# Attention scores and performer features computed two units at a time in two 64-row tiles of TensorE

### Which function is being tuned?

```python
# masked cross attention (the second one is the same without biases and mask)
scores = jnp.einsum('bnlh,bnph->bnlp', qm, km) / np.sqrt(HEAD_DIM)
scores = jnp.where(mask, scores, MASK_FILL)
attn = jax.nn.softmax(scores, axis=-1)
out = jnp.einsum('bnlp,bnph->bnlh', attn, vm)

# performer features, u is q or k of (b, heads, rows, 16), omega (64, 16)
def _phi(u, omega):
    proj = jnp.einsum('bhsk,mk->bhsm', u, omega)
    sq = 0.5 * jnp.sum(u * u, axis=-1, keepdims=True)
    stab = jnp.max(proj, axis=-1, keepdims=True)
    return jnp.exp(proj - sq - stab) / jnp.sqrt(M) + 1e-6
```

### What was edited?

The score and feature units are issued in pairs. Each unit of a pair takes 64 of the 128 rows: unit i of a pair uses the four heads in rows 64i to 64i+63 of a chunk of queries and keys. The block-diagonal keys shrink to four heads per chunk (128 rows by 4x128 columns). Each unit's 512 columns are written as two products of 256 columns, and the products of the two units alternate, each unit in its own bank. A pair waits for both of its banks. In the performer a unit's eight heads now are four of each chunk, so the later steps pick pairs of heads by `pair_of`, and VectorE's offset addition reads its squares in two strided pieces. The self attention's scores are as before.

```diff
+ROWS = UH * HD
...
+        KH = HH if own else UH
+        kbd = sb("kbd", [P, KB, KH, KC])
...
-                pool.tensor_tensor(kbd[:, j % KB, :, :], bc(kT[:, c, t, :][:, None, :], [P, HH, KC]),
+                pool.tensor_tensor(kbd[:, j % KB, :, :], bc(kT[:, c, t, :][:, None, :], [P, KH, KC]),
                                    table, ALU.mult).then_inc(ready.sem, 1)
...
-                        pe.matmul(bank[:, :], onesb[:, :], bc(fill[:, t, :, :], [P, UH, S]), start=True, stop=False)
-                        mm = pe.matmul(bank[:, :], qT[:, c, t * S:(t + 1) * S], keys, start=False, stop=True)
-                    else:
-                        mm = pe.matmul(bank[:, :], qT[:, c, t * S:(t + 1) * S], keys, start=True, stop=True)
...
+                def scores_pair(u):
+
+                    t, c = u // 4, u % 4 // 2
+                    pair = (u, u + 1)
+                    for w in pair:
+                        pe.wait_ge(wide.drained(w), wide.free(r, w))
...
+                    tile = [slice(i * ROWS, (i + 1) * ROWS) for i in range(2)]
+                    if kind == "masked":
+                        for w, rows_of in zip(pair, tile):
+                            pe.matmul(wide.bank(w)[:, :], onesb[rows_of, :], bc(fill[rows_of, t, :, :], [ROWS, UH, S]),
+                                      start=True, stop=False, skip_group_check=True)
+                    for part in range(2):
+                        for w, rows_of in zip(pair, tile):
+                            mm = pe.matmul(wide.bank(w)[:, part * 2 * S:(part + 1) * 2 * S], qT[rows_of, c, t * S:(t + 1) * S],
+                                           kbd[rows_of, (u // 2) % KB, 2 * part:2 * part + 2, :],
+                                           start=(kind != "masked" and part == 0), stop=True, skip_group_check=True)
+                            if part == 1:
+                                mm.then_inc(wide.filled(w), 1)
...
                 for s in range(STEPS):
-                    if s < UNITS:
+                    if s < UNITS and own:
                         scores(s)
-                    elif more:
+                    elif s < UNITS and s % 2 == 0:
+                        scores_pair(s)
+                    elif s >= UNITS and more:
                         prepare(r, s - UNITS)
...
-                    pe.matmul(wide.bank(u)[:, :], qk[:, w, c, t * S:(t + 1) * S], omega[:, :],
-                              start=True, stop=True).then_inc(wide.filled(u), 1)
+                def features_pair(u):
+
+                    t, w = u // 4, 1 - (u % 4) // 2
+                    for i in range(2):
+                        pe.wait_ge(wide.drained(u + i), wide.free(r, u + i))
+                    for c in range(2):
+                        for i in range(2):
+                            rows_of = slice(i * ROWS, (i + 1) * ROWS)
+                            mm = pe.matmul(wide.bank(u + i)[:, c * UH * NF:(c + 1) * UH * NF], qk[rows_of, w, c, t * S:(t + 1) * S],
+                                           omega[rows_of, i * UH * NF:(i + 1) * UH * NF], start=(c == 0), stop=True, skip_group_check=True)
+                            if c == 1:
+                                mm.then_inc(wide.filled(u + i), 1)
```

More of the change, by code:

```diff
@@ L229, in __init__ @@
         else:
-            self.spread = region.take(HH)
+            self.spread = region.take(UH)
             self.parts = region.take(1)
@@ L427, in attention_phase @@
         KB = 4
-        kbd = sb("kbd", [P, KB, HH, KC])
+        KH = HH if own else UH
+        kbd = sb("kbd", [P, KB, KH, KC])
         v = sb("v", [VR, G, VG, H, VW])
@@ L488, in _ @@
             pool.wait_ge(loaded.sem, all_loaded)
-            table = spread[:, :, :] if own else bc(spread[:, :, None], [P, HH, KC])
+            table = spread[:, :, :] if own else bc(spread[:, :, None], [P, KH, KC])
             def keys(turn, j, scored, ready):
@@ L635, in scores @@
                                        start=False, stop=True, skip_group_check=True)
-                    elif kind == "masked":
-                        pe.matmul(bank[:, :], onesb[:, :], bc(fill[:, t, :, :], [P, UH, S]), start=True, stop=False)
-                        mm = pe.matmul(bank[:, :], qT[:, c, t * S:(t + 1) * S], keys, start=False, stop=True)
-                    else:
-                        mm = pe.matmul(bank[:, :], qT[:, c, t * S:(t + 1) * S], keys, start=True, stop=True)
-                    mm.then_inc(wide.filled(u), 1)
+                    mm.then_inc(wide.filled(u), 1)
+                def scores_pair(u):
[3 more added lines that the diff above has]
+                        pe.wait_ge(wide.drained(w), wide.free(r, w))
+                    pe.wait_ge(*((kbd_early.sem, kbd_early.at(r - 1, u // 2 + 1)) if u // 2 < KB
+                                 else (kbd_late.sem, kbd_late.at(r, u // 2 - KB + 1))))
+                    tile = [slice(i * ROWS, (i + 1) * ROWS) for i in range(2)]
[10 more added lines that the diff above has]
+                                mm.then_inc(wide.filled(w), 1)
                 def turn(u):
@@ L1332, in attend, with pair_of @@
                         pe.wait_ge(wide.drained((what, c)), wide.full(r - 1, (what, c)))
-                def features(u):
-                    t, w, c = u // 4, 1 - (u % 4) // 2, u % 2
-                    pe.wait_ge(wide.drained(u), wide.free(r, u))
-                    pe.matmul(wide.bank(u)[:, :], qk[:, w, c, t * S:(t + 1) * S], omega[:, :],
-                              start=True, stop=True).then_inc(wide.filled(u), 1)
+                def pair_of(i, j):
+                    return j // 2 * 4 + i * 2 + j % 2
+                def features_pair(u):
[9 more added lines that the diff above has]
+                                mm.then_inc(wide.filled(u + i), 1)
                 def use(u):
-                    t, c = u // 4, u % 2
+                    t, i = u // 4, u % 2
                     pe.wait_ge(f_ready.sem, f_ready.at(r, u + 1))
                     keys = u % 4 < 2
-                    job = ("kv" if keys else f"q{c}", t)
-                    if c == 0 or not keys:
+                    job = ("kv" if keys else f"q{i}", t)
+                    if i == 0 or not keys:
                         pe.wait_ge(mid.drained(job), mid.free(r, job))
-                    if keys and c == 0:
+                    if keys and i == 0:
                         pe.wait_ge(wide.drained(("v", t // 2)), wide.full(r - 1, ("v", t // 2)))
                     for j in range(4):
-                        pair = c * 4 + j
+                        pair = pair_of(i, j)
                         two = f[:, u % FS, 2 * j:2 * j + 2, :].rearrange("p h m -> p (h m)")
@@ L1357, in use @@
                             mm = pe.transpose(mid.bank(job)[:, j * P:(j + 1) * P], two, ident[:, :])
-                    if c == 1 or not keys:
+                    if i == 1 or not keys:
                         mm.then_inc(mid.filled(job), 1)
                 def combine(u):
-                    t, c = u // 4, u % 2
-                    job = (f"q{c}", t)
+                    t, i = u // 4, u % 2
+                    job = (f"q{i}", t)
                     pe.wait_ge(mid.drained(job), mid.full(r, job))
-                    if c == 0:
+                    if i == 0:
                         pe.wait_ge(mid.drained(("kv", t)), mid.full(r, ("kv", t)))
@@ L1368, in combine @@
                     for j in range(4):
-                        pair = c * 4 + j
-                        mm = pe.matmul(out.bank(t)[:, pair * PW:(pair + 1) * PW], fT[:, c, j * P:(j + 1) * P], kv[:, t % 2, pair, :],
+                        pair = pair_of(i, j)
+                        mm = pe.matmul(out.bank(t)[:, pair * PW:(pair + 1) * PW], fT[:, i, j * P:(j + 1) * P], kv[:, t % 2, pair, :],
                                        start=True, stop=True)
-                    if c == 1:
+                    if i == 1:
                         mm.then_inc(out.filled(t), 1)
@@ L1390, in attend @@
                 for s in range(STEPS):
-                    if s < UNITS:
-                        features(s)
-                    elif more:
+                    if s < UNITS and s % 2 == 0:
+                        features_pair(s)
+                    elif s >= UNITS and more:
                         prepare(r, s - UNITS)
@@ L1498, in attend @@
                     if s < UNITS:
-                        t, w, c = s // 4, 1 - (s % 4) // 2, s % 2
+                        t, w, i = s // 4, 1 - (s % 4) // 2, s % 2
                         dve.wait_ge(wide.filled(s), wide.full(r, s))
@@ L1503, in attend @@
                         dve.wait_ge(mx_ready.sem, mx_ready.at(r, s + 1))
-                        dve.tensor_tensor(off[:, s % FS, :], mx[:, s % FS, :], half2[:, t, w, c * HH:(c + 1) * HH], ALU.add).then_inc(off_ready.sem, 1)
+                        squares = half2[:, t, w, :].rearrange("p (c i h) -> p i c h", c=CH, i=2)[:, i]
```

(7 more changed lines are left out.)

### Where does the old version spend its time?

One profiled execution on the slowest core, in us unless ns is written; L12 is line 12 of the kernel. 1 busy time (PEld: TensorE's weight loads), 2 busy tenths in 40 slices (PEclk: granted clock), 3 DMA queues, 4 the chain that ended last, 5 costly groups with the idle time before them and its releaser, 6 DMA issues. The chain is left out here.

```text
span 3331.4 us, 47316 instructions
## 1 busy us (share of the span) xinstructions
PE 2738.9 (82%) x14646; PEld 1823.4 (55%) x14655; DVE 1818.9 (55%) x3914; ACT 903.9 (27%) x1572; POOL 970.3 (29%) x943
## 2 busy tenths in 40 slices
PE   3999999899998456889888988879999940799992
PEld 1555555667676233566666655557676740466661
DVE  3666566667676888445555445547676633122223
ACT  0222222223232344233333222213333310222220
POOL 2433443343432233222222211222324206211110
PEclk9999999999999778787788789989999955899996
DMA  3000000100000000100000000000000082111114
GB/s 94 1 0 0 0 0 0 61 7 7 14 7 16 1 0 0 34 0 0 0 0 0 0 13 0 0 15 7 13 8 11 1 264 83 51 45 45 46 45 164
DMA packets 70806, 87.59 MB, mean 26 GB/s; under 512 B 7808, under 2 KB 63360, under 8 KB 70752
## 3 DMA queue, kind: packets, MB, share of 16 engines
q1 hardware_dynamic: 57536, 62.71, 6.2%
q0 software_dynamic: 6480, 17.77, 1.5%
q10 hardware_dynamic: 6736, 6.43, 0.6%
HBM read 55.55 MB, written 31.33 MB: 26 GB/s over the span
## 5 line engine op out<-in xcount | busy, mean ns | idle before, releaser
L499 POOL TENSOR_TENSOR self_kbd<-self_kT,weights_even 128x1280 f32<-128x1280 f32 x64 | 184.1, 2896 | 113.9 <-ACT self_kT L725 95.3
L1273 POOL TENSOR_TENSOR perf_f<-perf_f,perf_floor 128x512 f32<-128x512 f32 x128 | 133.2, 1040 | 225.8 <-ACT perf_f L1445 225.8
L2231 DVE TENSOR_TENSOR tile_y<-tile_silu,tile_up_bank 128x512 f32<-128x512 f32 x71 | 48.8, 688 | 231.6 <-PE tile_up_bank L2179 231.6
L2154 POOL DMA_INDIRECT pair<-tile_result,tile_home x71 | 68.0, 957 | 362.1 <-DVE tile_result L2252 361.7
L1337 PE MATMUL perf_wide_bank<-weights_odd,perf_qk 128*128 128x512 f32 x256 | 161.5, 731 | 3.0 <-DVE perf_f L1506 2.3
L499 POOL TENSOR_TENSOR cross_kbd<-cross_kT,weights_odd 128x1024 f32<-128x1024 f32 x64 | 120.3, 1898 | 92.7 <-DVE cross_kT L840 42.2
L499 POOL TENSOR_TENSOR mask_kbd<-mask_kT,weights_odd 128x1024 f32<-128x1024 f32 x64 | 120.4, 1898 | 91.1 <-DVE mask_kT L838 49.2
L1445 ACT ACTIVATE perf_f<-perf_f 128x512 f32<-128x512 f32 x128 | 80.6, 630 | 235.0 <-DVE perf_f L1506 235.0
L1502 DVE TENSOR_REDUCE perf_mx<-perf_wide_bank 128x8 f32<-128x512 f32 x128 | 87.9, 686 | 91.0 <-PE perf_wide_bank L1337 89.4
L2179 PE MATMUL tile_gate_bank<-moe_w,tile_xT 128*128 x284 | 135.4, 599 | 0.4 <-issue 0.4
L2195 PE MATMUL tile_res_bank<-moe_w,tile_yT 128*128 x568 | 134.2, 379 | 0.0
(11 more groups left out here) (351 smaller groups left out, 6398.1 us busy)
## 6 DMA issues: line engine op xcount, KB each, us to landing
slot_x<-moe_unused SPq DMA_DIRECT2D x1, 9159.0 KB, 37.0
tile_rows<-slot_x SPq DMA_DIRECT2D x71, 129.0 KB, 2.0
moe_w<-in_moe_w SPq DMA_DIRECT2D x8, 1024.0 KB, 13.4
sum_res<-pair SPq DMA_DIRECT2D x16, 512.0 KB, 6.2
stream<-in_x SPq DMA_DIRECT2D x4, 1024.0 KB, 14.3
mask_cin<-in_ctx SPq DMA_DIRECT2D x8, 512.0 KB, 3.8
cross_cin<-in_ctx SPq DMA_DIRECT2D x8, 512.0 KB, 3.9
moe_w<-in_moe_w SPq DMA_DIRECT2D x8, 512.0 KB, 12.2
```

The lines of the kernel that those rows point to most:

```text
L499: pool.tensor_tensor(kbd[:, j % KB, :, :], bc(kT[:, c, t, :][:, None, :], [P, HH, KC]), table, ALU.mult).then_inc(ready.sem, 1)
L1273: pool.tensor_tensor(flat, flat, bc(floor[:, :], [P, HH * NF]), ALU.add).then_inc(f_ready.sem, 1)
```

### How long did it take before?

| what | before |
|---|---|
| measured time, median | 3331.68 us |
| profiled execution, span | 3331.4 us |
| TensorE busy, whole span | 2738.9 us (82%) |
| VectorE / ScalarE / GpSimd busy | 1818.9 / 903.9 / 970.3 us |
| masked: score products L638, fill products L637, busy | 130.9, 48.6 us |
| cross: score products L640, busy | 133.6 us |
| performer: feature products L1337, busy | 161.5 us |
| GpSimd keys L499: masked, cross, busy (mean of one) | 120.4, 120.3 us (1898 ns) |

### What was predicted before the run?

The slower of TensorE and VectorE, mostly TensorE before, was taken to set the pace in the three phases. Recovered VectorE idle time of 26, 17 and 27 us made 3332 - 70 = 3262 us, range 3205 to 3320 us.

### What happened to the run time?

Slower: a run takes 0.53% more time than it did.

The kernel after takes 3346.22 us (median of 20 runs, 3334.63 to 3357.23) against 3330.02 us before (20 runs, 3313.31 to 3339.08). The ratio is 1.0053, 95% interval 1.0041 to 1.0065: a small loss, where a gain of 70 us was forecast. The profiled execution spans 3344.9 us, 13.5 us more than that of before.

A forecast was written before the change was run, and what follows sets the result against it.

The forecast's parts named there:

- a gain of 70 us: Whole kernel: about 26 us of VectorE idle time recovered in masked, 17 in cross, 27 in performer; 3332 to 3262 us.
- the strongest way to a slower kernel: Masked and cross: clock falls to 0.82, performer gains nothing, kernel takes about 3360 us; chance of slower 0.12.
- The sum of that way: Masked and cross: roughly 750 us of TensorE work, cut to about 640, becomes about 780 us at clock 0.82.
- two 64-row tiles run at once: Score, feature and fill products: row tiles overlap like column tiles, taking up to 237 us off TensorE.
- its idle time ahead of the row maxima: VectorE's waits for these products: at most 40.7 us masked, 32.6 cross, 91.0 performer, 164.3 in all, can be given back.
- shorter key multiplications on GpSimd would change nothing: Three changed phases: GpSimd's key multiplications halve, but TensorE hardly waits for them; no gain sized.

### Why was the prediction wrong?

The main cause: the change took work off TensorE, TensorE's granted clock fell, and the stretches at the lower level cost more than the pairs save. From before to after the clock of the masked, performer and cross phases went from 0.99, 0.82 and 0.99 to 0.93, 0.71 and 0.95, and the phases grew by 4.0, 5.0 and 5.2 us. With products whose results nobody reads put into TensorE's waits, and nothing taken away, the changed kernel went from 3346 us to 3281 us: the clocks came back to 0.99, 0.82 and 0.99, and the phases took 451.9, 568.3 and 432.1 us instead of 473.5, 593.3 and 447.3 us. By this measure the lost clock cost at least 21.6, 25.0 and 15.2 us. In the two attention phases, where the clock is then that of before, the change saves 17.6 us (masked) and 10.0 us (cross) against the 469.5 and 442.1 us of before, 27.6 us in all, and the lost clock took back 36.8 us. The Trainium skill, "TensorE: Matmul & The Clock Gate", Part 1, says that "the default state is throttled, and activity releases the throttle"; the runs with added products agree (0.95 to 0.99 in the cross phase).

- The step that failed: the prediction summed 70 us of gain, to 3262 us, as if the clock stayed at the 1.00, 0.82 and 1.00 that it had read for the masked, performer and cross phases. A lost clock was named only as the strongest way to a slower kernel, and sized differently: both attention phases at 0.82 and nothing gained in the performer, 3360 us. The mechanism of that rival came true, its sizes did not: the attention phases fell only to 0.93 and 0.95, and the performer, assumed to stay at 0.82, fell to 0.71. The sum of that way took 110 us off the two phases' TensorE work (750 to 640 us), though half of their score and fill products is up to 157 us.

- That two 64-row tiles run at once, expected because products on two column tiles overlap in the self attention, was right. A masked pair's score products occupy TensorE for 0.96 us, from their start to the next instruction's, against 1.73 us when the same pair was run on all 128 rows. Together with the fill products a steady masked pair went from 4.64 to 3.85 us.

- The gain itself was also sized too high. The prediction said that VectorE can give back only its idle time ahead of the row maxima, 40.7, 32.6 and 91.0 us in the masked, cross and performer phases, and took 26, 17 and 27 us of it. With the clocks brought back by the added products that idle time was 21.0, 20.2 and 83.9 us, so 19.7, 12.4 and 7.1 us were given back; with the clocks as they fell it was 13.4, 4.1 and nothing. Two terms were left out. First, the pairs: with three banks the second pair of a group waits until VectorE has drained a unit of the first, 2.09 us at the start of a masked group, where the kernel before had issued its third unit at once. Pairs on full rows, without any tiles, cost 24.7 us in the masked and 9.8 us in the cross phase, part of it through clocks of 0.97 and 0.98. Second, the steady pair: halving the fill's 0.22 us and the scores' 0.86 us per unit should bring it to 4.64 - 1.08 = 3.56 us; it takes 3.85 us. Of the 0.29 us more, 0.18 us lie where 64-row and 128-row products meet: 0.96 instead of 0.86 us from the scores to the transposes, 0.89 instead of 0.81 us from the products with the values to the next pair. The Trainium skill, "TensorEngine Tiling (Array Packing)", Key Properties, says that changing the tiling mode drains TensorE; these two gaps, 0.10 and 0.08 us longer, agree with it. The other 0.11 us lie almost all in the two blocks of transposes (0.49 and 0.47 instead of 0.43 us each), and why is not shown.

- That shorter key multiplications on GpSimd would change nothing was right as far as it could be read: their mean fell from 1898 to 1039 ns, and TensorE's waits in these phases name them neither before nor after.

- That products on half the array lower the clock by themselves does not hold in the attention phases: with every score and feature product issued twice in its 64-row tile, the clocks were 0.97 and 0.98, the same as with the pairs on full rows. In the performer that run reached 0.82 against 0.87 with full-row pairs, so a share of this kind is not ruled out there.

- The products whose results nobody reads are no proof that the change pays. In the performer of the kernel before they gained 34.6 us (588.3 to 553.7 us, clock 0.82 to 0.92), more than the 25.0 us in the changed one. So what the change is worth in the performer at an equal clock is not shown. With such products in both kernels, in the one before in the performer alone, the changed one takes 3281 us and the one before 3297 us: the attention phases are 31.0 us shorter, the performer 14.6 us longer. Why the changed performer reached only 0.82 with them was not settled; the two kernels had them in different places, each where it waited.

### What carries over to other kernels?

Before work is taken off TensorE, read the granted clock of the stretch, not only who waits for whom: where VectorE or ScalarE will set the pace afterwards, TensorE's new waits can drop it to 1.2 GHz, and here that turned 28 us of gain in the two attention phases into 9 us of loss. A pair of units on a ring of three banks is a coupling with a price of its own, so measure the pairing without the tiles. A discarded product placed in a wait is a quick test of whether the clock is the cause, but run it on the kernel before as well, or its gain is credited to the wrong change.

### What did the runs show of the hardware?

- A wait of 0.85 us, behind ten microseconds in which the records show TensorE without a gap, was followed by a stretch at 1.2 GHz in which a group of output products took 1.88 us instead of 1.10. With three more products of no use per group in such waits the cross phase ran at 0.99 instead of 0.95. The busy share did not tell the two levels apart: TensorE was busy for 2.00 of 2.00 us at clock 1.00 ahead of that wait, and for 2.00 of 2.00 us at 0.50 behind it.

- Full-row pairs in the performer, the same number of columns as before in another order, ran at clock 0.87 instead of 0.82 and made the phase 19.2 us shorter. Why was not examined.

- The four float32 products of 256 columns of a masked pair took 0.96 us on two tiles of 64 rows and 1.73 us on 128 rows: 1.8 times, not 2.
